# A four-pass graph attention kernel: products and negations moved between VectorE and ScalarE in the first and third layer

### Which function is being tuned?

```python
def conv(x, src, dst, edge_attr, ...):            # layers 1 to 3
    q, k, v, e = x @ Wq + bq, x @ Wk + bk, x @ Wv + bv, edge_attr @ We
    alpha = sum(q[dst] * (k[src] + e), -1) / sqrt(D)
    p = exp(alpha - segment_max(alpha, dst)[dst])
    w = p / segment_sum(p, dst)[dst]
    return segment_sum((v[src] + e) * w[:, None], dst) + x @ Ws + bs
# layers 1, 2: x = layer_norm(relu(conv(x))) * gamma + beta
# layer 3:     x = log_softmax(relu(conv(x)))
x = layernorm(x + layers_1_to_3(x))
# layer 4, four heads: scores, softmax over the edges of a destination, sum of weighted v[src], @ Wo
x = layernorm(x + layer_4(x))
```

### What was edited?

In the first layer the products `yout` = `RS` x `rmask` are made by ScalarE in eight instructions, as in the second and third layer, in place of one on VectorE. The node statistics write sum and sum of squares straight into one tile that keeps both, and the factor -1/D is applied once, at the start of the second layer. The node maximum is written negated, and the shift subtracts it. In all layers the two differences of `scores` are made by one instruction over a tile `pair`. In the third layer the division by the sum of weights is the scale of ScalarE's relu (eight instructions in place of one), its result goes to `t1` or `t2` by turns, the maximum comes out negated, the exponentials write into `RS`, a copy of the variance is gone, and the reciprocal is made ahead of the weighted sums.

```diff
         pv = prod
-        alpha = sb("alpha", [P, 2, NH * C])
+        pair = sb("pair", [P, 2, 2, NH * C])
         floor = sb("floor", [P, NH * C])
-        dif0 = sb("dif0", [P, NH * C])
         dif = sb("dif", [P, 2, 2, NH * C])
...
         NB = BLOCKS * C
-        nmean = sb("nmean", [P, NB])
-        nvar = sb("nvar", [P, NB])
+        nst_all = sb("nst_all", [P, 2, NB])
+        nmean, nvar = nst_all[:, 0, :], nst_all[:, 1, :]
         nrs_all = sb("nrs_all", [P, NB])
         nw = sb("nw", [P, 4, C])
-        nst3 = sb("nst3", [P, 2 * C])
         nsm3 = sb("nsm3", [P, 2, C])
...
             signal(s, 1, L3) for s in ("t1_made", "ag_turned", "agT_ready", "wo_ready", "t3_made", "cen_made"))
-        y_made, neg_made, exps_done, ln_ready, shift_made, x1_made = (
-            signal(s, 1, L2) for s in ("y_made", "neg_made", "exps_done", "ln_ready", "shift_made", "x1_made"))
+        neg_made, exps_done, ln_ready, shift_made, x1_made = (
+            signal(s, 1, L2) for s in ("neg_made", "exps_done", "ln_ready", "shift_made", "x1_made"))
         acc_out, rows_out, out_done = landing("acc_out", 3), landing("rows_out", 2), landing("out_done", 2, 16 * C, L3)
...
             return T[:, g % 3, :, :].rearrange("p c d -> p (c d)")[:, 0:C * D]
+
+        def rows_y(g):
+
+            return (t1, t2)[g % 2][:, :, :]
 
...
                     else:
-                        after(act, y_made, g - 1)
-                        after(act, exps_done, g - 1)
-                        nc.scalar.activation(t1[:, :, :], acc[:, g % 3, :, :], ACT.Relu).then_inc(relu_done.sem, 1)
+                        after(act, sinv_done, g)
+                        after(act, x1_made, g - 2)
+                        for s in range(C):
+                            ins = nc.scalar.activation(rows_y(g)[:, s, :], acc[:, g % 3, s, :], ACT.Relu, scale=sinv[:, s:s + 1])
+                        ins.then_inc(relu_done.sem, 1)
 
...
                     for c in range(C):
-                        ins = nc.scalar.activation(t1[:, c, :], t2[:, c, :], ACT.Exp, bias=sm[:, 5, c:c + 1], accum_out=sm[:, 6, c:c + 1])
+                        ins = nc.scalar.activation(RS[:, C + c, :], rows_y(g)[:, c, :], ACT.Exp, bias=sm[:, 5, c:c + 1], accum_out=sm[:, 6, c:c + 1])
                     ins.then_inc(exps_done.sem, 1)
...
                             node_scale(g, 2)
-                        if 0 < l < 3 and lo <= g - back < hi:
+                        if l < 3 and lo <= g - back < hi:
                             values(g - back)
...
                     after(dve, n_sq[t], b)
-                    sums_t = nst[t] if t < 2 else nst3
-                    rsum(sums_t[:, :], nrs[t][:, b % 2] if t < 2 else nrs3, AX.X).then_inc(c_link, 1); n_st = mark()
+                    if t < 2:
+                        s, q = nst[t][:, 0:C], nst[t][:, C:2 * C]
+                        ins = rsum(nst[t][:, :], nrs[t][:, b % 2], AX.X)
+                    else:
+                        s, q = nmean[:, b * C:(b + 1) * C], nvar[:, b * C:(b + 1) * C]
+                        ins = rsum(nst_all[:, :, b * C:(b + 1) * C], nrs3.rearrange("p (t c) d -> p t c d", t=2), AX.X)
+                    ins.then_inc(c_link, 1); n_st = mark()
                     need(n_st)
-                    s, q = sums_t[:, 0:C], sums_t[:, C:2 * C]
                     less, var = (nsm[t][:, 0:C], nsv[t][:, :]) if t < 2 else (nsm3[:, 0, :], nsm3[:, 1, :])
-                    if t == 2:
-                        tsc(nmean[:, b * C:(b + 1) * C], s, -1.0 / D, None, ALU.mult)
                     stt(less, s, -1.0 / (D * D), s, ALU.mult, ALU.mult).then_inc(c_link, 1); n_st = mark()
...
                     after(dve, n_shift, b - 1)
-                    rmax(nw[:, 0, :], nr2[:, b % 2], AX.X).then_inc(c_link, 1); n_red = mark()
-                    need(n_red)
-                    tsc(nw[:, 1, :], nw[:, 0, :], -1.0, None, ALU.mult).then_inc(n_max.sem, 1)
+                    rmax(nw[:, 1, :], nr2[:, b % 2], AX.X, negate=True).then_inc(n_max.sem, 1)
 
...
                     after(dve, n_x1, b - 1)
-                    tt(nshift[:, :], nw[:, 0, :], nw[:, 3, :], ALU.add).then_inc(n_shift.sem, 1)
+                    tt(nshift[:, :], nw[:, 3, :], nw[:, 1, :], ALU.subtract).then_inc(n_shift.sem, 1)
 
...
                     after(dve, prod_done, g)
-                    am = heads(alpha[:, b, :], l)
+                    am = heads(pair[:, b, 1, :], l)
                     rsum(am.rearrange("p h c -> p c h"), prod[:, :, :].rearrange("p c (h f) -> p c h f", h=H), AX.X).then_inc(c_link, 1); alpha_done = mark()
...
                         am = heads(floor[:, :], l)
-                        tsc(am, heads(alpha[:, b, :], l), -1.0e9 / scale_of(l), None, ALU.max).then_inc(c_link, 1); floored = mark()
+                        tsc(am, heads(pair[:, b, 1, :], l), -1.0e9 / scale_of(l), None, ALU.max).then_inc(c_link, 1); floored = mark()
                         need(floored)
...
                     m = maxima_of(g)
-                    tt(heads(dif0[:, :], l), maxima_of(g, 1), step_cols(pen, g).unsqueeze(1).broadcast_to([P, H, C]), ALU.add).then_inc(c_link, 1); dif0_done = mark()
+                    tt(heads(pair[:, b, 0, :], l), maxima_of(g, 1), step_cols(pen, g).unsqueeze(1).broadcast_to([P, H, C]), ALU.add).then_inc(c_link, 1); prior_done = mark()
                     after(dve, ex_ready, g - 2)
-                    tt(heads(dif[:, b, 1, :], l), heads(alpha[:, b, :], l), m, ALU.subtract)
-                    need(dif0_done)
-                    tt(heads(dif[:, b, 0, :], l), heads(dif0[:, :], l), m, ALU.subtract).then_inc(dif_ready.sem, 1)
+                    need(prior_done)
+                    both = [P, 2, H, C]
+                    tt(dif[:, b, :, 0:H * C].rearrange("p t (h c) -> p t h c", h=H), pair[:, b, :, 0:H * C].rearrange("p t (h c) -> p t h c", h=H),
+                       m.unsqueeze(1).broadcast_to(both), ALU.subtract).then_inc(dif_ready.sem, 1)
 
...
                     need(s_done)
+                    if l == 2:
+                        after(dve, relu_done, g - 1)
+                        nc.vector.reciprocal(heads(sinv[:, :], l), sums_of(g)).then_inc(sinv_done.sem, 1)
 
...
                     ins.then_inc(acc_done.sem, 1)
-                    if l == 2:
-                        after(dve, y_made, g - 1)
-                        nc.vector.reciprocal(heads(sinv[:, :], l), sums_of(g)).then_inc(sinv_done.sem, 1)
                     if l == 3:
...
                     else:
-                        link(tsc(sm[:, 3, :], sm[:, 1, :], 0.0, None, ALU.max))
-                        copy(sm[:, 2, :], sm[:, 3, :]).then_inc(stats_done.sem, 1)
+                        tsc(sm[:, 3, :], sm[:, 1, :], 0.0, None, ALU.max).then_inc(stats_done.sem, 1)
 
...
                         tt(rmask[:, :], rstd[:, :], step_cols(own, g), ALU.mult).then_inc(rmask_done.sem, 1)
-                        if g < L1:
-                            after(dve, rmask_done, g)
-                            landed(dve, rows_out, g - 2)
-                            tt(yout[:, g % 2, :, :], RS[:, 0:C, :], wide(rmask[:, :]), ALU.mult).then_inc(value_ready.sem, 1)
                     else:
...
 
-                def normalised(g):
+                def row_maxima(g):
                     after(dve, relu_done, g)
-                    after(dve, sinv_done, g)
-                    tt(t2[:, :, :], t1[:, :, :], wide(sinv[:, 0:C]), ALU.mult).then_inc(y_made.sem, 1)
-                    after(dve, y_made, g)
-                    rmax(sm[:, 4, :], t2[:, :, :], AX.X).then_inc(c_link, 1); max_made = mark()
-                    need(max_made)
-                    tsc(sm[:, 5, :], sm[:, 4, :], -1.0, None, ALU.mult).then_inc(neg_made.sem, 1)
+                    rmax(sm[:, 5, :], rows_y(g), AX.X, negate=True).then_inc(neg_made.sem, 1)
 
...
                     after(dve, ln_ready, g)
-                    tt(shift[:, :], sm[:, 4, :], sm[:, 7, :], ALU.add).then_inc(shift_made.sem, 1)
+                    tt(shift[:, :], sm[:, 7, :], sm[:, 5, :], ALU.subtract).then_inc(shift_made.sem, 1)
                     after(dve, shift_made, g)
-                    tt(RS[:, C:2 * C, :], t2[:, :, :], wide(shift[:, :]), ALU.subtract).then_inc(c_link, 1); lsm_made = mark()
+                    tt(RS[:, C:2 * C, :], rows_y(g), wide(shift[:, :]), ALU.subtract).then_inc(c_link, 1); lsm_made = mark()
                     need(lsm_made)
...
                         link(tt(nvar[:, :], nvar[:, :], nrs_all[:, :], ALU.mult))
-                        link(tt(nmean[:, :], nmean[:, :], nrs_all[:, :], ALU.mult))
+                        link(stt(nmean[:, :], nmean[:, :], -1.0 / D, nrs_all[:, :], ALU.mult, ALU.mult))
                         tt(nvar[:, :], nvar[:, :], nrs_all[:, :], ALU.mult).then_inc(n_w, 1)
...
                         if l == 2 and lo <= g - 1 < hi:
-                            normalised(g - 1)
+                            row_maxima(g - 1)
```

### Where does the old version spend its time?

How to read it: one execution, slowest core, us unless ns; L and a number is a source line. 1 busy time by engine, 2 the same in 40 slices (tenths; PEclk the granted TensorE clock), 3 DMA queues, 4 the chain that set the end, 5 groups by cost and what they waited for, 6 DMA issues and landing times. The chain is left out here.

```text
span 3482.8 us, 44823 instructions
## 1 busy us (share of the span) xinstructions
PE 2129.6 (61%) x11023; PEld 1611.4 (46%) x11023; DVE 2829.6 (81%) x8896; ACT 1652.9 (47%) x5440; POOL 2298.0 (66%) x2371
## 2 busy tenths in 40 slices
PE   5756786777777477777756666664544444444442
PEld 1125665566656366665535555553433333333331
DVE  9965796999999878888869999998677776777675
ACT  0015686666666468788846666665111111111110
POOL 7777777565656277777466555550777777777774
PEclk8757897888888788888877787786666666666665
DMA  3149855555555356666534333331211111111110
GB/s 62 25 103 269 244 175 140 145 140 145 146 142 142 97 147 180 176 171 176 157 84 108 105 94 105 103 96 52 58 48 45 49 49 45 46 48 49 46 40 21
DMA packets 413495, 372.10 MB, mean 107 GB/s; under 512 B 259419, under 2 KB 265807, under 8 KB 413237
## 3 DMA queue, kind: packets, MB, share of 16 engines
q1 hardware_dynamic: 335501, 295.73, 28.1%
q0 software_dynamic: 75520, 73.10, 11.6%
q10 hardware_dynamic: 2216, 0.42, 0.1%
HBM read 206.51 MB, written 167.29 MB: 107 GB/s over the span
## 5 line engine op out<-in xcount | busy, mean ns | idle before, releaser
L552 POOL DMA_INDIRECT T<-rows,rowL x784 | 748.4, 955 | 250.0 <-issue 234.3
L552 POOL DMA_INDIRECT T<-x_and_rows,src_i x392 | 384.6, 981 | 230.8 <-issue 115.7
L552 POOL DMA_INDIRECT T<-rows,rowF x392 | 373.6, 953 | 230.5 <-PE psT L694 118.7
L552 POOL DMA_INDIRECT x<-in_x,dst_i x392 | 392.2, 1001 | 135.8 <-issue 131.5
L555 POOL DMA_INDIRECT out<-yout,out_i x392 | 389.3, 993 | 133.2 <-issue 118.6
L740 PE MATMUL psKV<-wkv,fT 128*128 128x128 f32 x2352 | 394.2, 318 | 0.0
L740 PEld LDWEIGHTS psKV<-wkv,fT 128*128 128x128 f32 x2352 | 333.6, 219 | 84.5 <-issue 84.5
L1301 DVE SCALAR_TENSOR_TENSOR XS<-XS,cont,V 128x64 f32<-128x64 f32 x1173 | 334.9, 285 | 38.8 <-DVE acc L1335 0.2
L1335 DVE SCALAR_TENSOR_TENSOR acc<-acc,ex,prod 128x64 f32<-128x64 f32 x1173 | 334.3, 285 | 37.6 <-issue 0.7
L713 PE MATMUL psX<-ident,XS 128*128 128x128 f32 x588 | 132.4, 368 | 320.0 <-DVE XS L1301 320.0
L725 PE MATMUL psQ<-wq,xT 128*128 128x128 f32 x1568 | 323.1, 371 | 7.8 <-ACT xT L922 7.8
(11 more groups left out here) (303 smaller groups left out, 5668.3 us busy)
## 6 DMA issues: line engine op xcount, KB each, us to landing
acc_rows<-acc SPq DMA_DIRECT2D x196, 256.0 KB, 2.4
rows<-yout SPq DMA_DIRECT2D x147, 256.0 KB, 2.1
V<-rows SPq DMA_DIRECT2D x147, 256.0 KB
rows<-nval SPq DMA_DIRECT2D x96, 256.0 KB, 2.4
S<-rows SPq DMA_DIRECT2D x96, 256.0 KB
T<-in_edge_attr SPq DMA_DIRECT2D x81, 256.0 KB
T<-in_edge_attr SPq DMA_DIRECT2D x66, 224.0 KB
T<-rows,rowL POOLq DMA_INDIRECT x784
```

Source lines behind the costliest of these rows:

```text
L552: nc.gpsimd.indirect_dma_start(tile, None, table, bass.IndirectOffsetOnAxis(index, 0)).then_inc(semaphore, 16)
```

### What were the times without the change?

| | |
|---|---|
| runs | 3481.28, 3494.33, 3497.84 us, median 3494.33 |
| profiled execution | 3484.62 us, span 3482.8 us |
| busy | DVE 81%, POOL 66%, PE 61%, ACT 47% |
| 600 to 1000 us (first layer) | DVE 374.06, ACT 275.00, PE 308.02, POOL 242.62 us of 400.00 |
| 1700 to 2100 us (mostly third layer) | DVE 347.38, ACT 247.43, PE 256.48, POOL 229.57 us of 400.00 |
| 2800 to 3400 us (fourth layer) | DVE 422.70, ACT 99.82, PE 257.44, POOL 457.06 us of 600.00 |
| one step | first layer 12.85 us, third 13.0 to 13.1 us |
| chain that ended last, share of the span | POOL 21%, issue 7%, DVE 1% |
| L950, ACT, yout<-RS,rmask, 8 per step in the second and third layer | 197.0 us busy for x784, that is 2.0 us per step |

### What was predicted before the run?

VectorE was taken to set the pace in the first and third layer, GpSimd's transfers in the fourth. Savings of 47 + 59 = 106 us off 3494 gave 3388, put at 3390 us, between 3370 and 3424 us.

### Did it help?

New time over old: 0.973, so faster.

| | before | after |
|---|---|---|
| median of the runs | 3494.79 us (4 runs) | 3388.64 us (4 runs, 3381.78 to 3408.87) |
| ratio, 95% interval | | 0.973, 0.9699 to 0.9761 |
| profiled execution, span | 3482.8 us | 3386.5 us |
| first layer, step (median; 48 distances) | 12.91 us; 618.2 us | 12.07 us; 577.5 us |
| second layer | 10.60 us; 505.3 us | 10.67 us; 508.7 us |

A step is the distance between two starts of the product that opens `scores` (L1270 before, L1274 after) in VectorE's timeline; the second number is from the first to the 49th. The two spans differ by 96.3 us. Of these 40.7 and 48.0 us came off the steps of the first and third layer; the second layer gave back 3.4 us and the fourth 0.9. The rest, about 12 us, lies ahead of the first layer (6.0 us) and in the stretches between the layers (6.0 us).

A forecast was written before the change was run, and what follows sets the result against it.

The forecast's parts named there:

- The products of the first layer: First layer, mask to sums: 0.85 us, of which about 0.14 stay once the multiplication goes to ScalarE, so 0.71 us go.
- The node negation: First layer, the negation after the node maximum: with its wait, removing it saves 0.18 us per step.
- the scaling of the mean: First layer, node statistics: removing the mean's scaling saves 0.08 us per step.
- VectorE sets the pace of the two layers: First and third layer: VectorE never idles inside a step, 49 steps of about 12.9 us and 49 of about 13.1 us.
- The division and negation of the third: Third layer, division to statistics: of 1.57 us only the maximum, 0.62, remains, so 0.95 us go per step.
- The reciprocal that moved ahead of the sums: Third layer: the moved reciprocal costs the same in its new place.
- ScalarE stays just off the path: First and third layer: ScalarE's added 2.0 and some 1.3 us per step fall mostly into its waits, 1.8 us or more.
- The relu of the first layer: ScalarE, first layer: it may start half a microsecond late; its consumer on VectorE comes more than 3 us later.
- The fourth layer doesn't move: Fourth layer: GpSimd's 16 indirect transfers per step set the pace, so the joined difference brings nothing there.
- The terms, 47 + 59 us: First layer 0.97 us per step, 47 us in all; third layer 1.21 us per step, 59 us in all.
- elsewhere it waits for the same predecessor and hides as much as it removes: Layers other than the fourth: the joined difference of `scores` neither gains nor costs time.
- the dropped copy: Third layer, the copy of the variance: with its wait, removing it saves some 0.26 us per step.

### Why was the prediction right, and where a step of it missed?

**Main cause.** The first and third layer run at the pace of VectorE's program order, and the change took operations out of it, while ScalarE did their work in time in which it had waited. The products of the first layer on ScalarE alone took the span from 3482.8 to 3450.3 us, the third layer's part alone (division inside the relu, maximum negated, copy dropped) to 3427.8 us. Added, that is 87.5 of the 96.3 us between the spans of before and after. (By the medians the two parts brought 29.9 and 48.1 us against 3482.03 us for the kernel before.) The node negation and the scaling of the mean had no run of their own; their worth is read from the steps, below.

**VectorE sets the pace of the two layers: right.** In both kernels VectorE's timeline has next to no idle time inside these steps (none from 600 to 1130 us, and 0.6 us before and 0.2 us after from 1800 to 2300 us), and every removed operation came off the step by about the distance to its successor's start. The products of the first layer: mask to sums 0.81 us before, 0.12 after (means). The division and negation of the third: 1.52 us before, 0.60 after (means). The reciprocal that moved ahead of the sums costs the same in its new place, as forecast: mask, sums and reciprocal together took 2.73 us before and 2.74 after.

**ScalarE stays just off the path: right.** It gained 158.8 us of busy time, and the step did not follow it. From 1800 to 2300 us, in the third layer, its waits ahead of the square were 66.9 us in 38 steps before (1.8 us each) and 12.2 us in 41 steps after (0.3 us each). Its wait ahead of the logarithm of the variance went from 60.1 to 26.3 us. The view of waits after (line, releaser, total us, times, longest):

```profile
ACT lnv L973 <- DVE sm L1378: 26.3, 26, 1.3
...
ACT RS L964 <- DVE RS L1403: 12.2, 41, 0.5
```

The relu of the first layer was forecast half a microsecond late. It started 0.03 us behind the end of the sums before the change and 0.7 to 1.6 us behind it after (median 0.8), which did no harm, as the row statistics that need it start 5.0 us behind the end of the sums. The price of an operation there agrees with the Trainium skill, ScalarE: Activation LUTs, "What ACT_TABLE_LOAD costs": 280 ns plus 0.833 ns per element with a pointer operand, by which 64 elements take an estimated 333 ns, less 93 ns of overlap between neighbours; the trace has 333 ns in the mean and 2.00 us for eight.

**The fourth layer doesn't move: right.** From its first product to the end 1022.3 us before and 1023.2 after, with GpSimd's transfers on the chain.

**The terms, 47 + 59 us: each too large.** The step was forecast to lose 0.97 us in the first layer, and its median lost 0.84; it was forecast to lose 1.21 us in the third and lost 1.07. Over 96 distances the two layers gave 88.7 us, where the terms make 104. The step that missed is "elsewhere it waits for the same predecessor and hides as much as it removes", said of the joined difference. The joined instruction started 0.27 us after its predecessor where the second of the two had started after 0.20, and the stretch up to the next operation grew by 0.10 us in the first layer and 0.07 us in the third (means). With the difference taken apart again the steps of the three layers together took 16.4 us less, and the kernel 3378.01 us instead of 3388.64. It was not the joining: with one of the two waits ahead of the joined instruction dropped, as VectorE had passed the same event before, it started after 0.20 us, and the kernel took 3377.56 us; with both waits kept and their order turned, so that the event that comes last is waited for first, it started after 0.20 us too, 3377.7 us. Before the change the two waits had stood ahead of two different instructions. That accounts for 0.10 of the missing 0.13 us in the first layer and for half of the missing 0.14 in the third. The second layer's step grew by the same 0.07 us, and its 505.3 us became 508.7; in the three kernels without the costly pair of waits it took 502.0 to 504.0. Of the other terms, the dropped copy, estimated at 0.26 us, was worth 0.22, and the first layer's running sums took 0.03 us longer beside the busier ScalarE; that the two are connected was not tried. The node negation was worth 0.20 us instead of 0.18. The scaling of the mean was worth 0.12 us instead of 0.08, as the stall of 0.11 us that some steps had behind it went too.

**The total: close by luck.** The forecast of 3390 us is 1.4 us above the median of 3388.64, closer than its terms deserve. Of the 104 us that the terms make over 96 distances, 15 did not come, and the second and fourth layer were 4.3 us slower. Against that stand 12.0 us from stretches for which nothing was forecast: 6.0 us ahead of the first layer, and 6.0 us between the layers. The change touches only two of the last passes of the node functions ahead of the first layer, and over the seven profiled kernels the first step starts anywhere from 558.6 to 567.7 us (564.6 us with the kernel before, 558.6 us after), so those 6.0 us are not shown to be its work. The last 10 us lie in the starting point: the median of 3494.79 us is 10.2 above the profiled execution of the same kernel, and the kernel before took a median of 3482 to 3484 us in the later runs.

**The stretches between the layers** are 6.0 us shorter after than before; which part of the change did it is open.

### What carries over to other kernels?

Where one engine's program order sets the step, price a removed operation by the distance from its start to its successor's, not by its duration; then look whether the engine that takes the work over waits long enough in the same step, and where. A small operation that fills the time in which its neighbour would wait anyway costs nothing, so joining it with another brings nothing: the prior term and the differences took 0.29 us as three instructions and 0.30 as two, in the third layer. When two waits stand ahead of one instruction, drop the one that the engine has passed already, or put the one that is met last first: that was worth 0.07 us each time here, which is 10 us over the 147 steps of three layers; the medians fell by 11 us, within their spread.

### What did the runs show of the hardware?

On VectorE an instruction that waits for its predecessor's result starts 0.20 us behind the start of one over 8 elements per partition, and 0.72 us behind one over 512; one that doesn't wait for it starts 0.08 and 0.60 us behind. The Trainium skill, VectorE: DVE Perf Modes, "The DRAIN you can't avoid", has eight copies that take the same time with a semaphore after each as with one after the last: "the semaphore costs nothing extra here". In this kernel the pairs with a wait start 0.12 us further apart than those without, at either size, and the measurement decides. These are different pairs of one kernel; no run took a single such wait away and left all else.

Two waits ahead of one instruction cost 0.07 us more than one if the first to be waited for is long met and the second is the predecessor's (0.27 against 0.20 us), and nothing the other way round (0.20 us). It was tried at two places, the joined difference and the node shift. The kernel before already had both kinds: its product `yout` waited first for the mask and then for a store, its row sum first for the row difference and then for the last values, at 0.19 and 0.73 us, no more than with one wait:

```profile
1010.38 0.73 DVE L1384 TENSOR_TENSOR yout<-RS,rmask 128x512 f32<-128x512 f32 x1
...
2011.47 0.69 DVE L1405 TENSOR_TENSOR RS<-t,shift 128x512 f32<-128x512 f32 x1
2012.20 0.69 DVE L1408 TENSOR_TENSOR RS<-RS,x 128x512 f32<-128x512 f32 x1
```

Its node shift waited in the costly order, and started 0.80 us behind the residual:

```profile
1001.91 0.69 DVE L1243 TENSOR_TENSOR XS<-V,t 128x512 f32<-128x512 f32 x1
1002.71 0.17 DVE L1234 TENSOR_TENSOR nshift<-nw 128x8 f32<-128x8 f32 x1
```
